# The last batch's period of a vision block re-ordered on four engines, with products on TensorE that nobody reads

**Profiler page.** One profiled execution on the slowest core, in us unless ns is written; L12 is line 12 of the kernel. 1 busy time (PEld: TensorE's weight loads), 2 busy tenths in 40 slices (PEclk: granted clock), 3 DMA queues, 4 the chain that ended last, 5 costly groups with the idle time before them and its releaser, 6 DMA issues.

```text
span 1446.9 us, 24114 instructions
## 1 busy us (share of the span) xinstructions
PE 1314.0 (91%) x8496; PEld 1092.2 (75%) x8496; DVE 914.9 (63%) x1607; ACT 807.4 (56%) x1215; POOL 282.2 (20%) x310
## 2 busy tenths in 40 slices
PE   7989999999999999999999999997965999999990
PEld 7979847876884887588588758853545999999990
DVE  7336645854874586378458737828754777677763
ACT  6635475457446555654754565453534666666654
POOL 0000000130030013002200300121134444344433
PEclk9989989999999999999999999998666999999995
DMA  7822002012111201110120111012105454555336
GB/s 261 217 38 43 23 20 62 0 46 56 36 41 29 51 14 44 47 44 8 58 51 18 44 43 34 4 39 59 56 23 189 103 110 89 111 109 116 62 43 185
DMA packets 84816, 95.08 MB, mean 66 GB/s; under 512 B 24061, under 2 KB 67765, under 8 KB 83722
## 3 DMA queue, kind: packets, MB, share of 16 engines
q1 hardware_dynamic: 68874, 78.17, 19.6%
q0 software_dynamic: 15200, 15.41, 6.6%
q10 hardware_dynamic: 672, 0.61, 0.2%
HBM read 46.21 MB, written 28.85 MB: 52 GB/s over the span
## 4 chain that ended last, share of the span: by engine, by line
PE 74%; DVE 12%; ACT 6%; issue 4%; SPq 2%; DMA 1%; DVEq 0%; POOL 0%; ACTq 0%; POOLq 0%
PE tokacc L1216 33%; PE psG L1866 13%; PE side L1332 4%; PE psY L1876 4%; PE pair L1304 3%; ACT pr L1092 3%; DVE mx L711 3%; PE pair L1345 2%; PE psY L1880 2%; PE tokacc L1277 2%; SPq L464 2%; PE psT L1851 2%; PE pair L1238 2%; DVE early L530 2%; DVE den L577 1%
## 5 line engine op out<-in xcount | busy, mean ns | idle before, releaser
L1216 PE MATMUL tokacc<-wk,early 128*128 128x192 f32 x3456 | 598.9, 331 | 11.9 <-ACT early L1027 10.3
L1216 PEld LDWEIGHTS tokacc<-wk,early 128*128 128x128 f32 x3456 | 562.2, 191 | 48.6 <-issue 34.5
L711 DVE TENSOR_REDUCE mx<-pair 128x2 f32<-128x1024 f32 x168 | 198.0, 1218 | 69.1 <-PE pair L1304 65.8
L1016 ACT ACTIVATE early<-early,fb 128x1024 int32<-128x1024 f32 x96 | 109.7, 1144 | 165.6 <-PE tokacc L1216 165.6
L1092 ACT ACTIVATE pr<-pair 128x1024 f32<-128x1024 f32 x168 | 161.4, 1044 | 64.8 <-PE pair L1345 64.7
L530 DVE SCALAR_TENSOR_TENSOR early<-early,fb 128x1024 f32<-128x1024 f32 x96 | 122.8, 1279 | 115.6 <-ACT early L1016 114.9
L1866 PE MATMUL psG<-zz,w13h 128*128 128x256 f32 x960 | 169.4, 284 | 0.0
L2102 POOL DMA_INDIRECT token_sums<-ysb,zin x80 | 129.2, 1615 | 182.9 <-DVE ysb L2021 126.0
L1027 ACT ACTIVATE early<-early 128x1024 f32<-128x1024 f32 x112 | 113.6, 1014 | 60.8 <-DVE early L547 60.7
L1866 PEld LDWEIGHTS psG<-zz,w13h 128*128 128x128 f32 x960 | 136.8, 190 | 0.0
L1866 PE MATMUL psG<-zz,w13l 128*128 128x256 f32 x640 | 128.3, 282 | 0.0
(11 more groups left out here) (250 smaller groups left out, 1640.7 us busy)
## 6 DMA issues: line engine op xcount, KB each, us to landing
early<-in_x SPq DMA_DIRECT2D x16, 512.0 KB, 3.7
slot_rows<-pr SPq DMA_DIRECT2D x4, 1940.0 KB, 22.5
zin<-slot_rows SPq DMA_DIRECT2D x40, 194.0 KB, 2.4
early<-in_w SPq DMA_DIRECT2D x4, 1536.0 KB, 7.0
w13r<-in_w SPq DMA_DIRECT2D x4, 1536.0 KB, 7.6
wk<-in_wtok SPq DMA_DIRECT2D x9, 576.0 KB, 10.3
qx<-high SPq DMA_DIRECT2D x160, 32.0 KB, 2.0
kx<-high SPq DMA_DIRECT2D x160, 32.0 KB, 2.0
```

The lines of the kernel that those rows point to most:

```text
L711: nc.vector.tensor_reduce(mx[x][:, t, k:k + n + 1:n], p[:, :, :], AX.X, ALU.max, negate=True).then_inc(left[place(i, unit(i, ("a", u)))[0] ...
L1016: nc.scalar.activation(feat[:, a, :].bitcast(I32), xt[:, c:c + 2, :].rearrange("p c n -> p (c n)"), ACT.Copy, scale=fb[:, f:f + 1]).then_i ...
L1216: last = nc.tensor.matmul(tokacc[:, t, 0:D], feat[:, slot % RING_F, m * SEQ + t * P:m * SEQ + (t + 1) * P], wk[:, kt, :], start=(slot == 0 ...
```

**Old kernel.**

| quantity | value |
|---|---|
| time, median of 3 runs | 1452.41 us (1443.70, 1452.41, 1452.99) |
| the profiled execution's own time, its span | 1448.74 us, 1446.9 us |
| mean granted TensorE clock (share of full) | 0.949 |
| TensorE busy | 1314.0 us (91%) |
| VectorE busy | 914.9 us (63%) |
| ScalarE busy | 807.4 us (56%) |
| GpSimd busy | 282.2 us (20%) |

**Reference program.**

```python
h = einsum('bnf,of->bno', concat([sin(2*pi*x*f), cos(2*pi*x*f)]), W)      # 8 x 512 x 192
h = layernorm(h + attention(h, w_qkv, b_qkv, w_proj, b_proj))             # 12 heads of 16
...
logits = h @ gate_w.T                                                     # 8 experts
top_p, top_i = top_k(softmax(logits), 2); w = top_p / sum(top_p)
buf[expert * 1280 + place] = h                                            # place: running count within the expert
z = 2 * buf; z = z * rsqrt(mean(z * z) + 1e-6) * norm_w
g, u = split(z @ w13.T)
y = buf + (silu(g) * u) @ w2.T
out = layernorm(h + sum over the two picks of w * y)
```

**Change tried.** It changes these orders and engines:

- The sixteen half-width units of the first pass (`HALVES_A`) have batch 6's `spreads` and `normed` between them on VectorE; the tail steps behind them follow in another order, on VectorE and on TensorE (`LATE_TAIL`, `THIRD`, the order after the last `weigh`).
- Of the third group's spread, the 12 DMAs with jh = 0 go to GpSimd's queue in place of SyncE's, with a semaphore of their own.
- ScalarE takes the squares and the scaling of batch 6 two and one groups earlier; GpSimd sends the first two of batch 6's eight scatters before the root of the half's spread, and the others behind it.
- At the end the loads of the sums alternate between SyncE's and ScalarE's queues, the runs are (1, 1, 2, 1, 1, 1, 1) batches in place of (2, 2, 2, 1, 1), and VectorE normalises the last two batches in place of ScalarE.
- `idle(count)` on TensorE issues products of the identity with `wp` into `psO` that nobody reads: 7 and 3 in the first pass of the last period, 5 before the last projection, and 3 ahead of each of the two last `set_out` (by the diff 21 in all).

```diff
 LATE_ROWS_LAST = 4
-LATE_TAIL = {6: ("turned", 6), 7: ("logits", 6), 8: ("projected", 7, 0), 9: ("placed", 6), 10: ("turned", 7, 0),
-             11: ("logits", 7, 0)}
+LATE_TAIL = {5: ("turned", 6), 7: ("logits", 6), 9: ("placed", 6), 10: ("projected", 7, 0)}
 THIRD = ([("projected", 6)] + [("a",) + half for half in HALVES_A]
-         + [("turned", 6), ("logits", 6), ("projected", 7, 0), ("placed", 6), ("turned", 7, 0), ("logits", 7, 0),
-            ("projected", 7, 1), ("placed", 7, 0), ("turned", 7, 1), ("logits", 7, 1), ("placed", 7, 1)])
+         + [("turned", 6), ("logits", 6), ("placed", 6), ("projected", 7, 0), ("turned", 7, 0), ("projected", 7, 1),
+            ("logits", 7, 0), ("placed", 7, 0), ("turned", 7, 1), ("logits", 7, 1), ("placed", 7, 1)])
+SPREADS_AT, NORMED_AT = 8, 12
 QTILES = TILES // 2
...
         doubled, share_step, late_spread = sem("doubled"), sem("share_step"), sem("late_spread")
+        third_spread = sem("third_spread")
         NORM_STEPS, TAIL_STEPS, POOL_STEPS, WEIGHT_STEPS = 2 * QUADS, 29, 2, 7
...
                 for to, w, s, jh, n, src in pieces:
-                    if is_last(bt) and g and jh:
+                    if is_last(bt) and (g == 2 or g == 1 and jh):
                         continue
...
                         residual()
-                for k, s in HALVES_A:
+                for x, (k, s) in enumerate(HALVES_A):
+                    if x == SPREADS_AT:
+                        spreads()
+                    if x == NORMED_AT:
+                        normed()
                     third_filled(dve, "a", k, s)
                     most(k, raw[:, s:s + 1, :], (s,), third_left)
-                spreads()
                 dve.wait_ge(mlate_full, LAST + 1)
...
                 last_normalise(0, 0)
-                normed()
+                turned()
                 last_normalise(0, 1)
-                turned()
                 last_normalise(0, 2)
                 picked()
+                named()
+                last_normalise(1, 0)
+                placed()
                 residual0, spreads0, normed0, turned0, picked0, placed0, named0, _, weighted0 = last_tail(LAST, 0)
...
                 spreads0()
-                named()
-                placed()
-                last_normalise(1, 0)
+                last_normalise(1, 1)
                 normed0()
-                last_normalise(1, 1)
+                last_normalise(1, 2)
                 turned0()
-                last_normalise(1, 2)
-                picked0()
                 residual1, spreads1, normed1, _, picked1, placed1, _, lengths1, weighted1 = last_tail(LAST, 1)
...
                 spreads1()
+                picked0()
+                normed1()
                 placed0()
-                normed1()
                 lengths1()
...
                         leave(n // 2 - 1)
-                    if n == 7:
+                    if n == 5:
                         act.wait_ge(h1_in, LAST)
                         squares_of(h1, 0, TILES)
-                    if n == 9:
+                    if n == 8:
                         act.wait_ge(doubled, 1)
...
                 def first_of(k):
-                    if k in (0, 6):
-                        pe.wait_ge(qk_spread[LAST_A[k][0] // 2], 16 * 24 * BATCHES)
+                    if k == 0:
+                        pe.wait_ge(qk_spread[0], 16 * 24 * BATCHES)
+                    elif k == 6:
+                        pe.wait_ge(qk_spread[2], 16 * 24 * LAST + 16 * 12)
+                        pe.wait_ge(third_spread, 16 * 12)
                     elif k == 4:
...
+
+                def idle(count):
+                    for _ in range(count):
+                        nc.tensor.matmul(psO[:, 0:D], ident, wp[:, 0, :], start=True, stop=True)
+
                 def turn(*half):
...
                         projected([PROJECT_AT[g]], LAST - 1)
+                    if ("a", 0) in two:
+                        pe.wait_ge(osb_in, LAST * QUADS)
+                        idle(7)
                     if ("a", FIRST_HALF + 1) in two:
                         rows(0, mrow_full)
+                        idle(3)
                 halves((0, 1))
...
                 weigh(NPV - 1)
+                turn(LAST, 0)
+                pe.wait_ge(osb_in, LAST * QUADS + 2 * QUADS)
+                idle(5)
                 project(LAST, 1)
+                choose(LAST, 0)
+                idle(3)
                 set_out(LAST, 0)
...
                 choose(LAST, 1)
+                idle(3)
                 set_out(LAST, 1)
...
                                         src[first:first + HD, 1, :].bitcast(F32)).then_inc(late_spread, 16)
+            filled_up(pool, LAST - 1, b_unit(LAST - 1, 3 * TILES - 1, 1))
+            pool.wait_ge(low_in, 3 * LAST + 3)
+            for to, w, s, jh, n, src in pieces:
+                if not jh:
+                    first, at = w * 64 + jh * 32 + s * HD, 64 * s + HD * n
+                    nc.gpsimd.dma_start(to[at:at + HD, 4 + jh, :].bitcast(F32),
+                                        src[first:first + HD, 2, :].bitcast(F32)).then_inc(third_spread, 16)
...
-            def sent(first, n, rows_of):
+            def sent(first, n, rows_of, some=slice(None)):
...
                         c = t * TOPK + k
+                        if c not in range(TILES * TOPK)[some]:
+                            continue
                         nc.gpsimd.indirect_dma_start(
...
             weights(LAST - 1)
-            root_of_spread(LAST, halves[0])
             pool.wait_ge(z_in, LAST)
             pool.wait_ge(scaled_in, 1)
-            sent(0, TILES, sidx)
+            sent(0, TILES, sidx, slice(0, 2))
+            root_of_spread(LAST, halves[0])
+            sent(0, TILES, sidx, slice(2, None))
+            root_of_spread(LAST + 1, halves[1])
             kept_share(0, kept)
-            root_of_spread(LAST + 1, halves[1])
             pool.wait_ge(scattered, LAST * 16 * TILES * TOPK)
...
     rstd_in, pool_step, shift_in = sem("rstd2_in"), sem("pool2_step"), sem("shift_in")
-    res_in, written = sem("res_in"), sem("written")
-
-    RUNS = ((0, 2), (2, 4), (4, 6), (6, 7), (7, 8))
+    res_in, res_last, written = sem("res_in"), sem("res_last"), sem("written")
+
+    RUNS = ((0, 1), (1, 2), (2, 4), (4, 5), (5, 6), (6, 7), (7, 8))
+    BY_DVE = 6
     ident = cst[:, C_ID:C_ID + P]
...
             sp.wait_ge(y_out[s], 32 * NG * E // 2)
+        for b in range(0, BATCHES, 2):
+            sp.dma_start(f[:, b, :, :], sums[0:TOKENS, :].rearrange("(b t p) d -> b p t d", t=TILES, p=P)[b]).then_inc(got[b], 16)
         for b in range(BATCHES):
-            sp.dma_start(f[:, b, :, :], sums[0:TOKENS, :].rearrange("(b t p) d -> b p t d", t=TILES, p=P)[b]).then_inc(got[b], 16)
-        for n, (first, end) in enumerate(RUNS):
-            for b in range(first, end):
+            if b < BY_DVE:
                 sp.wait_ge(res_in, b + 1)
-                sp.dma_start(out[b].rearrange("(t p) d -> p t d", p=P), f[:, b, :, :]).then_inc(written, 16)
+            else:
+                sp.wait_ge(res_last, b - BY_DVE + 1)
+            sp.dma_start(out[b].rearrange("(t p) d -> p t d", p=P), f[:, b, :, :]).then_inc(written, 16)
         sp.wait_ge(written, BATCHES * 16)
...
+        for s in range(2):
+            act.wait_ge(y_out[s], 32 * NG * E // 2)
+        for b in range(1, BATCHES, 2):
+            act.dma_start(f[:, b, :, :], sums[0:TOKENS, :].rearrange("(b t p) d -> b p t d", t=TILES, p=P)[b]).then_inc(got[b], 16)
         for n, (first, end) in enumerate(RUNS):
+            if first >= BY_DVE:
+                break
             act.wait_ge(shift_in, n + 1)
...
+        def ended(n, first, end):
+
+            dve.wait_ge(rstd_in, n + 1)
+            for b in range(first, end):
+                for m in range(TILES):
+                    last = nc.vector.tensor_scalar(f[:, b, m, :], f[:, b, m, :], mv[:, b, m, 0:1], rstd[:, b, m:m + 1],
+                                                   ALU.subtract, ALU.mult)
+                last.then_inc(res_last, 1)
+
         for n, run in enumerate(RUNS):
...
             if n:
-                shifts(n - 1, *RUNS[n - 1])
-        shifts(len(RUNS) - 1, *RUNS[-1])
+                (ended if RUNS[n - 1][0] >= BY_DVE else shifts)(n - 1, *RUNS[n - 1])
+        ended(len(RUNS) - 1, *RUNS[-1])
```

**Predicted.** Before the experts, a chain hopping from SyncE's spread issue to VectorE's maxima, then TensorE and VectorE alternating, was taken to bound the last period. Gains of 4, 2.5, 2.5 and 2 sum to 11 us of 1449 to 1452: 1440 us, range 1431 to 1449.

**Outcome.** New time over old: 0.9873, so faster.

The changed kernel took 1432.99 us (median of 4 runs, 1430.42 to 1434.61), the kernel before beside it 1452.7 us: a ratio of 0.9873, 95% interval 0.9834 to 0.9913. It is 1.3% faster. The kernel before spreads widely (1439.2 to 1457.1 us in 23 later runs, median 1451.4). The profiled execution of the changed kernel took 1433.75 us, its span is 1431.9 us, mean granted TensorE clock 0.958. The profiled execution of the kernel before (1448.74 us) was itself 2.7 to 4.0 us shorter than the medians of its runs, so the profiles show 15.0 us where the medians differ by 18 to 20.

The account below looks back on a forecast made before the run.

Parts of the forecast that it names:

- the two waits: TensorE's second-pass loop, last period: removing waits of 3.6 and 2.9 us, less some picking given back, gains 4 us.
- the spread: Last period: 12 pieces of 0.59 us leave SyncE's queue, but VectorE's maxima follow close behind, so 2.5 us gained.
- the products that nobody reads: On TensorE: they take under 10 us, nearly all in waits, and can lift the clock in part, gaining 2 us.
- the end: Final normalising, 9.30 and 4.38 us on ScalarE: a quarter goes to VectorE, loads use two queues; 2.5 us gained.
- the picking: The first half's picking, estimated at 3 us, moves behind the second half's spreads and gives back some gain.
- The strongest way to the other side: Idle products delay the next scores, VectorE's chain still lowers the clock; with 24 spread DMAs late on GpSimd, 1455 us.

**Why the prediction was right, and where its terms were not.**

The forecast was 1440 us in a range of 1431 to 1449, and the kernel took 1433.0: inside the range and on the forecast side, but "faster by over 1%" had been given 0.40 and "within 1%" 0.58, so the likelier class was the wrong one. The expected sum was 11 us; the medians fell by 18 to 20 us, the two profiles' spans by 15.0. By the two profiles the two waits gave 8.8 us net (9.6 in the loop, less 0.8 behind it) against 4 forecast, the spread and the products that nobody reads together 5.3 against 4.5, and the end 1.6 against 2.5.

**Main cause.** TensorE worked in its second-pass loop on two steps of batch 7's first half (turning its normed rows, and the logits of the turned rows), for each of which it had to wait on VectorE while the weighings stood behind them. With these two steps moved behind the last weighing and the last projection, and nothing else of the change, the loop from the first weighing to the end of the last took 40.4 us in place of 48.7, and the kernel 1444.4 us in place of 1451.4. With them put back in the changed kernel the loop took 47.6 us against 39.15, and the kernel 1440.6 us against 1433.0. It is the only part that gained when it was run alone. The second cause is a joint one, the earlier spread together with the products that nobody reads: they shorten the stretch ahead of the loop from 33.9 to 30.35 us, and the products the one behind it from 7.3 to 5.6. Taking either away costs as much by the medians as putting the two steps back (9.7 and 7.8 us, against 7.6), so these costs can't be added up.

**The two waits, forecast at 4 us net.** The mechanism was right, the size was off. The step was "removes two waits of 3.6 and 2.9 us, less part of a picking estimated at 3 us", that is 6.5 less 2.5. It left out the steps' own products, 1.06 and 1.88 us, which left the path too: 3.6 + 2.9 + 1.06 + 1.88 is 9.4 us, and the loop lost 8.3 us with that part alone and 9.6 with the whole change. (The loop took 37.5 to 40.6 us in four kernels that have its new order, so the difference of 1.3 between these two means nothing.) It also charged too much for the picking: VectorE's picking for the first half runs from 1064.6 to 1066.7 us in the changed kernel, 2.1 us, about half of it while GpSimd works out the root of the second half's spread, and the stretch from the last projection to the experts grew by 0.8 us only. With that part alone it grew by 2.4 us, of which 1.0 is the picking and 1.2 a load of the rows that took 3.58 us in that execution against 2.35.

**The spread, forecast at 2.5 us.** Taking 12 of its DMAs from SyncE's queue, each 0.59 us of issue, was seen as limited by VectorE's maxima close behind, "busy 16.56 of 20 us". That row was misread: of VectorE's time from 980 to 1000 us only 5.8 us are maxima, and 10.1 are the reciprocals of batch 6's divisions. With the spread put back the period was 7.4 us longer. The stretch from the period's first value product to the first weighing was 33.9 us in the kernel before, 32.7 with the earlier spread but without the products that nobody reads, 36.1 with the products but the old spread, and 30.35 with both. With both, the scores that need this spread start 3.6 us sooner. Without the products they start only 1.3 us sooner, as TensorE is still busy with part projections at the lower clock when the spread has landed. The forecast added two terms that are not independent.

**The products that nobody reads, forecast at 2 us.** They are 21. In the changed kernel they are worth 3.7 us in the period (7.8 us between the medians, 1440.8 without and 1433.0 with, in two different sets of runs; in the profiles another 2.1 us lie ahead of the period, where TensorE's code is the same, and the rest was not placed). In the kernel before they cost: 1454.8 us against 1451.4, ratio 1.0034. Seven of them run at 991.8 to 994.3 us, where TensorE had waited 3.05 us for the first maxima, which stand behind batch 6's last division on VectorE. Before, the granted clock fell behind that wait, from 1.00 (2.4 GHz) to 0.50 (1.2 GHz) between 994 and 996, and stayed there until about 1002; in the changed kernel it is 1.00 up to 1012. With the products but the late spread it fell later, at about 1000, in a wait of 3.79 us for the spread, and the scores behind it ran at 0.50. From these scores to the first weighing took 2.1 us longer than in the kernel before. The chain of waits shows most of that as three of the products themselves: they stood between two scores for 1.90 us at the lower clock, where in the changed kernel they took 1.14 us and the scores behind them still had to wait for VectorE. So the products don't only raise the clock; they also move the time at which it falls, and they are free only where TensorE waits anyway. How much of the loss is the clock's and how much the products' own was not separated by a run. Five more run while VectorE divides, ahead of the last projection: 2.22 us at full clock in place of 3.90, in the kernel before as in the changed one. The Trainium skill, page "TensorE: Matmul & The Clock Gate", section "HAM oscillation — how this bites in real kernels", says that a wait for data lets the gate throttle TensorE, so that the next burst starts at half rate; the trace agrees, with 0.50 granted behind the 3.05 us wait.

**The end, forecast at 2.5 us.** It is 1.6 us in the two profiles, and with the old end put back into the changed kernel the stretch behind the experts was 2.6 us longer (35.2 against 32.6 us), so the size was about right; the times, 1434.2 us with the old end and 1433.0 with the new, can't tell the two apart. The computing itself ended sooner than that: before, ScalarE's last row came 31.2 us after the experts' last product and the span ended 3.0 us later; in the changed kernel VectorE's last came 27.3 us after it and the span ended 5.3 us later. Of 3.9 us gained in computing, 2.3 went to the last stores, which the forecast had not counted: in these 5.3 us no engine works and the DMA engines are 0.72 busy.

**The strongest way to the other side** (the products delay the next scores and the clock falls all the same, 1455 us) did not come about in the changed kernel. In the kernel before with the products alone it came about in part: three products stood 1.92 us on the chain ahead of scores, and the clock fell, but in a wait of 3.60 us for SyncE's spread and not for VectorE. That it took 1454.8 us there is luck, as the 1455 was given for the spread on GpSimd.

**What to carry to other kernels.**

When an engine's queue has a step in it that waits for another engine, count as gain of moving it the wait and the step's own work, if what stands behind it in the queue is what the end hangs on; the place it moves to is nearly free if the engine waits there anyway (here the stretch it moved to grew by 0.8 us). Products that only keep TensorE's clock up must be tried together with the change that brings the next work forward: here they cost 0.3% alone and gained up to 0.5% in company, and the trace shows the difference in two places, where the clock falls and whether the products fill a wait or stand on the chain. Do not add the gains of an earlier transfer and of a better clock: in one stretch they were 1.3 and -2.2 us alone, and 3.6 together. And a busy share doesn't say with what: see which instructions fill it before taking it for a limit.

**What the runs showed of the hardware.**

- The granted clock over the same code ahead of the last period differs from execution to execution (0.98 and 1.00 in the window from 500 to 700 us in two kernels with the same instructions there), and the last period starts between 985.3 and 990.8 us. A difference of 5 us between two single executions shows nothing here.
- The issue of a DMA took about the same on two queues: 0.59 us a piece on SyncE's, 0.61 on ScalarE's, and 2.0 to 2.4 us to landing for 32 KB. The Trainium skill, page "DMA: Bandwidth & Descriptors", section "Anatomy of one DMA — SWDGE (gpsimd) path", puts the fixed cost at about 2.0 us for the path from GpSimd; the trace shows 2.0 to 2.1 for GpSimd's pieces too. So 24 such pieces on one queue are 14 us of issue, and with 12 of them on a third queue the last one landed 12.2 us after the period's first value product, in place of 15.8.
- At its lower level the clock stretches part projections from 1.24 to 2.27 us and weighings from 1.07 to 1.93 us, both 1.8 times.
- The clock also fell where no single wait was long: in the kernel before it is 1.00 from 1002 to 1012 us and 0.50 from there, and TensorE's waits from 1005 to 1013 us are five, of 0.16 to 1.30 us.
